# Exchanging blocks of transposed probabilities: from a trip through DRAM to sixteen transfers within SBUF

**Profiler page.** How to read it: one execution, slowest core, us unless ns; L and a number is a source line. 1 busy time by engine, 2 the same in 40 slices (tenths; PEclk the granted TensorE clock), 3 DMA queues, 4 the chain that set the end, 5 groups by cost and what they waited for, 6 DMA issues and landing times.

```text
span 2015.8 us, 26834 instructions
## 1 busy us (share of the span) xinstructions
PE 2005.4 (99%) x8750; PEld 1641.9 (81%) x8750; DVE 1598.8 (79%) x2834; ACT 783.8 (39%) x1201; POOL 20.8 (1%) x41
## 2 busy tenths in 40 slices
PE   9999999999999999999999999999999999999999
PEld 5888888888888888888888888888888888888887
DVE  7787888878888788787877888788887888878872
ACT  3234425344352443524334253443534334244340
POOL 0000000000000000000000000000000000000000
PEclk9999999999999999999999999999999999999999
DMA  4552634436254463534625445263443625446252
GB/s 167 171 185 105 216 119 143 169 116 221 101 169 144 138 215 121 154 131 152 207 109 173 141 144 186 104 217 116 149 163 120 222 96 173 139 143 216 79 156 95
DMA packets 182600, 306.57 MB, mean 152 GB/s; under 512 B 16688, under 2 KB 147760, under 8 KB 174384
## 3 DMA queue, kind: packets, MB, share of 16 engines
q1 hardware_dynamic: 181184, 303.12, 45.4%
q10 hardware_dynamic: 1392, 3.15, 0.4%
HBM read 201.34 MB, written 104.86 MB: 152 GB/s over the span
## 4 chain that ended last, share of the span: by engine, by line
PE 82%; DMA 9%; SPq 3%; DVE 3%; issue 1%; ACT 1%; DVEq 0%; ACTq 0%
PE ps L425 27%; PE ps L427 27%; PE ps L426 27%; DMA scratch<-blocks_out 6%; DMA blocks_in<-scratch 2%; SPq L314 2%; DVE blocks_out L1133 1%; ACT prob L754 1%; DMA w_pt<-wp_t 1%; PE ps L680 1%; DVE prob L1126 1%; DVE ps L1108 1%; SPq L322 0%; ACT s_buf L747 0%; DVE row_inv L1124 0%
## 5 line engine op out<-in xcount | busy, mean ns | idle before, releaser
L426 PE MATMUL ps<-up_lo,tv_hi 128*128 128x512 f32 x1024 | 398.3, 389 | 0.0
L425 PE MATMUL ps<-up_hi,tv_hi 128*128 128x512 f32 x1024 | 398.3, 389 | 0.0
L427 PE MATMUL ps<-up_hi,tv_lo 128*128 128x512 f32 x1024 | 398.3, 389 | 0.0
L764 ACT ACTIVATE up_hi<-blocks_in 128x1024 fp32r<-128x1024 f32 x128 | 135.9, 1061 | 303.0 <-DMA blocks_in<-scratch 303.0
L427 PEld LDWEIGHTS ps<-up_hi,tv_lo 128*128 128x128 f32 x1024 | 192.2, 188 | 39.9
L425 PEld LDWEIGHTS ps<-up_hi,tv_hi 128*128 128x128 f32 x1024 | 192.2, 188 | 39.9
L426 PEld LDWEIGHTS ps<-up_lo,tv_hi 128*128 128x128 f32 x1024 | 192.2, 188 | 39.8
L784 ACT ACTIVATE tv_hi<-x_in 128x512 fp32r<-128x512 f32 x120 | 75.4, 633 | 321.9 <-DVE x_in L952 197.7
L425 PE MATMUL ps<-ms_hi,x_hi 128*128 128x512 f32 x512 | 199.3, 389 | 0.0
L426 PE MATMUL ps<-ms_lo,x_hi 128*128 128x512 f32 x512 | 199.2, 389 | 0.0
L427 PE MATMUL ps<-ms_hi,x_lo 128*128 128x512 f32 x512 | 199.2, 389 | 0.0
(11 more groups left out here) (161 smaller groups left out, 3354.4 us busy)
## 6 DMA issues: line engine op xcount, KB each, us to landing
scratch<-blocks_out SPq DMA_DIRECT2D x512, 128.0 KB, 3.5
blocks_in<-scratch SPq DMA_DIRECT2D x128, 512.0 KB, 3.8
x_in<-x SPq DMA_DIRECT2D x62, 512.0 KB, 5.4
res<-x SPq DMA_DIRECT2D x64, 256.0 KB, 3.9
blocks_in<-x SPq DMA_DIRECT2D x64, 256.0 KB, 3.6
out<-res SPq DMA_DIRECT2D x64, 256.0 KB, 2.6
out<-blocks_in SPq DMA_DIRECT2D x64, 256.0 KB, 2.5
ms_hi<-sum_parts SPq DMA_DIRECT2D x15, 1024.0 KB, 5.7
```

The lines of the kernel that those rows point to most:

```text
L425: nc.tensor.matmul(acc, left_hi, right_hi, start=start, stop=False, skip_group_check=adds)
L426: nc.tensor.matmul(acc, left_hi, right_lo, start=False, stop=False, skip_group_check=adds)
L427: return nc.tensor.matmul(acc, left_lo, right_hi, start=False, stop=stop, skip_group_check=adds)
L764: nc.scalar.activation(pt_tile(up_hi, n), fetched(n), ACT.Copy).then_inc(s_pthi, 1)
```

**Old kernel.**

| | before |
|---|---|
| time of the profiled execution | 2018.04 us |
| its span in the trace | 2015.8 us |
| TensorE busy | 2005.4 us (99%) |
| VectorE busy | 1598.8 us (79%) |
| ScalarE busy | 783.8 us (39%) |
| granted TensorE clock | 1.0 |
| DMA traffic | 306.57 MB |

**Computes.**

```python
xn = group_norm(x, gn_gamma, gn_beta)              # x: (16, 512, 32, 32), 32 groups
q = conv1x1(xn, wq, bq).reshape(B, C, H * W)
k = conv1x1(xn, wk, bk).reshape(B, C, H * W)
v = conv1x1(xn, wv, bv).reshape(B, C, H * W)
energy = jnp.einsum('bci,bcj->bij', q, k) * C ** (-0.5)
attn = jax.nn.softmax(energy, axis=-1)
out = jnp.einsum('bij,bcj->bci', attn, v).reshape(B, C, H, W)
return conv1x1(out, wp, bp) + x
```

**Patch.** Each tile's blocks are now copied from `blocks_out` to `blocks_in` by 16 transfers of 32 partitions x 1 KB, one for each pair of a source and a destination group of 32 partitions. All wait first for the transposed tile and for a free buffer in `blocks_in`. Each tile index has a semaphore of its own for their arrival, and the transpose that overwrites `blocks_out` waits on it.

```diff
-            def spill(b, n):
+            def exchange(b, n):
+
                 sp.wait_ge(s_blocks, NT * b + n + 1)
-                blocks = blocks_out[:, n % 2, :].rearrange("p (r t a) -> p r t a", r=NQ, t=NT)
-                for q in range(NQ):
-                    sp.dma_start(scratch[tile_of(n), :, :, q, :].rearrange("r b e -> b r e"),
-                                 blocks[q * Q:(q + 1) * Q, :, :, :].rearrange("b r t a -> b r (t a)")
-                                 ).then_inc(s_spill, 16)
-
-            def fetch(b, n):
-                sp.wait_ge(s_spill, 16 * NQ * (NT * b + n + 1))
                 if n >= 2:
                     sp.wait_ge(s_ptlo, NT * b + n - 1)
-                sp.dma_start(blocks_in[:, n % 2, :],
-                             scratch[tile_of(n)].rearrange("r b q e -> (r b) (q e)")).then_inc(s_fetch, 16)
+                e = N // NQ
+                for r in range(NQ):
+                    for q in range(NQ):
+                        sp.dma_start(blocks_in[r * Q:(r + 1) * Q, n % 2, q * e:(q + 1) * e],
+                                     blocks_out[q * Q:(q + 1) * Q, n % 2, r * e:(r + 1) * e]).then_inc(s_fetch[n], 16)
...
             def split_pt(b, n):
-                act.wait_ge(s_fetch, 16 * (NT * b + n + 1))
+                act.wait_ge(s_fetch[n], 16 * NQ * NQ * (b + 1))
...
             def transpose_blocks(b, n):
-                if not (at_start(b) and n < 2):
-                    dve.wait_ge(s_spill, 16 * NQ * (NT * b + n - 1))
+                if n >= 2:
+                    dve.wait_ge(s_fetch[n - 2], 16 * NQ * NQ * (b + 1))
+                elif not at_start(b):
+                    dve.wait_ge(s_fetch[NT - 2 + n], 16 * NQ * NQ * b)
```

More of the change, by code:

```diff
@@ L144, in build @@
         s_out_b = sem("s_out_b")
-        s_spill = sem("s_spill")
-        s_fetch = sem("s_fetch")
+        s_fetch = [sem(f"s_fetch{n}") for n in range(NT)]
         s_met = sem("s_met")
@@ L363, in body @@
                         load_a(b, 1)
-                    spill(b, n)
-                    fetch(b, n)
+                    exchange(b, n)
                 if has_next:
```

**Forecast.** TensorE was taken to bound the kernel, busy 2005.4 of 2015.8 us. About 10 us lost in each of 16 images, 160 us, against some 5 us of removed waits, gave 2180 us, with 2080 to 2250 holding it 8 times in 10.

**Outcome.** The kernel now needs 27.8% more time.

The changed kernel took 2585.41 us (median of 6 runs, 2585.06 to 2590.67) beside 2023.47 us for the kernel before: a ratio of 1.2783, 95% interval 1.2769 to 1.2796. The forecast was 2180 us, between 2080 and 2250. Its profiled execution has a span of 2585.6 us, and over 16 images that is 35.6 us more per image than the 2015.8 us of before.

A forecast was written before the change was run, and what follows sets the result against it.

The forecast's parts named there:

- What bounds the kernel: TensorE, busy 2005.4 of 2015.8 us; removed waits can give back about 10 us at most, only part at the exchange.
- The direction and its mechanism: Sync queue at the exchange: 16 issues outgrow 5 us per tile, delaying ScalarE's splits and copies for TensorE; slower 0.87.
- The price of an issue: On the sync queue: about 0.45 us per issue, hardly by size, so sixteen take 7.2 us per tile against 5.
- What the backlog costs: End of score stage: TensorE stands 6.5 us at the third tile, 3 to 5 us later, about 10 us per image.
- The other side: Sync queue: at most 0.25 us per 32-row issue, 4 us per tile, 2017 us; faster 0.08, within 0.2% 0.05.

**Why the prediction was wrong.**

The main cause is the sync queue's issue time. With 16 transfers per tile the queue issues for 10.16 us per tile (112 issues in 71.15 us) where a tile took 5.2 us before, waits included, and the arrival of each tile, the splits of ScalarE (which make the high parts of a fetched tile) and so TensorE follow that step. With the same bytes moved within SBUF in 8 transfers per tile, 5.3 us of queue, but blocks not brought to their places, the kernel took 2010.13 us instead of 2585.41 us. With the old way through DRAM kept and only its four stores per tile cut into 16, it took 2409.18 us instead of 2017.06 us.

- **What bounds the kernel: right.** TensorE was busy for all but 10 us, and removing the DRAM trip could give back little. With four transfers per tile within SBUF, the exchange itself and part of the data left out, the kernel won about 9 us (2007.97 beside 2017.06 us).
- **The direction and its mechanism: right.** The prediction said that the price is per issue, hardly by size, that 16 issues outgrow the old queue time, and that TensorE then waits for copies behind ScalarE's splits. With 16 transfers of a quarter of the bytes each, the issues stayed as they were (71.11 us for 112), and TensorE's waits in the changed kernel are those named: 144.4 us for copies of partial scores, 171.9 us at the low parts of V.
- **The price of an issue: the step that failed first.** "About 0.45 us" was read from stores to DRAM and from loads of x, and taken for any transfer. The new transfers took 0.635 us each, so a tile took 10.16 us instead of the 7.2 us of the forecast. The 0.45 us was right for what it was read from: with the old stores cut into 16, also of 32 KB, an issue took 0.46 us. Being small is not what made the new ones dear. That the price differs by kind of transfer could be seen before: in the kernel before, a load of `res` held the queue for 0.572 us and a store of `res` for 0.614 us, beside 0.438 us for a store to `scratch` (medians of one issue's own duration).
- **What the backlog costs: too small, too.** The prediction took 6.5 us at the third tile and 3 to 5 us for the rest, about 10 us per image. The third tile's split already came 13.8 us later after the image's first issue (31.7 instead of 17.9 us); that TensorE's wait behind it, 6.3 us, lies near the 6.5 us is chance, as waits of 3.3 and 1.7 us had gone before it in that image. And every further tile behind the queue added its own excess: 8 x (10.16 - 5.2) is 40 us, the eighth tile's split came 41 us later (87.3 instead of 46.2 us), and an image took 35.6 us longer. Even with the forecast's 7.2 us the same sum is 8 x (7.2 - 5.2) = 16 us. The sum runs a few us high: with the stores through DRAM cut into 16 it gives 8 x (8.9 - 5.2) = 30 us, and an image took 25.3 us longer (148.4 instead of 123.1 us).
- **A term left out: the clock.** In one image 10.1 of the 36.3 us lost are matmuls at a lower clock, which fell after TensorE had stood idle; over the span its busy time grew by 154.5 us. This is a part of the loss and does not come on top of the queue's sum, which at 40 us covers all of it. What the lower clock cost by itself stays open, as no run keeps it up.
- **The other side**, a kernel as fast as before, asked for at most 0.25 us per issue of 32 partitions within SBUF. No shape came near it: 0.59 us was the median of one issue's own duration with 8 KB as with 32 KB.

**What to carry to other kernels.**

Before a transfer is cut into pieces, multiply the pieces by the queue's time per issue, taken from the trace for transfers of that kind, and compare it with the time from tile to tile when the queue does not hold them up; bytes and landing time do not show this limit. Here tiles came 5.1 us apart by themselves, as the kernel with four transfers per tile showed: 5.3 us of queue per tile cost next to nothing, 8.9 us cost 392 us. Where the queue is slower, each tile adds its excess, so take the sum over all tiles that pass through it in a stage; it came out some 4 us per image above the measured loss, in the changed kernel and in the one with 16 stores per tile through DRAM. The shorter path with 8 or 4 issues per tile, the exchange itself left out, was worth 0.3 to 0.4% here, and 16 issues instead of 5 cost 28%.

**What the runs showed of the hardware.**

Within one kind of transfer the time of an issue on the sync queue hardly depended on the bytes; from kind to kind it differed. Medians of one issue's own duration: 0.590 us for 8 KB, 0.591 us for 32 KB, 0.597 us for 64 KB and 0.603 us for 120 KB within SBUF; 0.421 us for 32 KB and 0.438 us for 128 KB in stores to `scratch` in DRAM. What makes the difference stays open. It isn't the path within SBUF alone, as loads and stores of `res` between SBUF and DRAM, in rows of 1 KB, were dear as well. All issues of three lines of the kernel before, each with its shortest, median and longest duration in ns:

```profile
L314 SPq DMA_DIRECT2D scratch<-blocks_out x512: 306/438/1632, 73.2 to 1964.2; - x171
L330 SPq DMA_DIRECT2D res<-x x64: 540/572/959, 113.3 to 1986.1; - x64
L334 SPq DMA_DIRECT2D out<-res x64: 587/614/644, 132.7 to 1991.1; - x64
```

TensorE's matmuls show two rates. The timeline of TensorE in the kernel after, behind a wait of 6.29 us:

```profile
1228.63 0.79 PE L420 MATMUL ps<-x_hi,up_hi 128*128 128x512 f32 x1 [6.29 <-ACT s_buf L742]
1229.22 0.63 PE L421 MATMUL ps<-x_lo,up_hi 128*128 128x512 f32 x1
1229.65 0.63 PE L422 MATMUL ps<-x_hi,up_lo 128*128 128x512 f32 x1
...
1232.64 0.42 PE L420 MATMUL ps<-ms_hi,x_hi 128*128 128x512 f32 x1
1232.90 0.40 PE L421 MATMUL ps<-ms_lo,x_hi 128*128 128x512 f32 x1
```

After the wait they start 0.43 us apart, and from 1232.90 on 0.23 us apart; the second is the rate of the whole kernel before. The granted clock of the slow stretch (the column behind the five engines) is 0.50, where the kernel before had 1.0:

```profile
1228.70:1232.60 3.90, 3.90 (x9) 3.07 (x10) 1.12 (x3) 0.37 (x1) 0.00 (x0) 0.50 0.20 52
```

By "TensorE: Matmul & The Clock Gate" of the Trainium skill, section "What's actually happening", the clock has two states, 1.2 and 2.4 GHz. The trace agrees: at a granted clock of 0.50 a matmul of the same shape starts nearly twice as far behind the one before it.
